# Scale rows by a DRAM write and a broadcast read instead of TensorE transposes

## What was changed

For all tiles but the last, ACT writes the 128 scales of the tile to a row in DRAM (`store_scale`, right after the tile's transposing transfer is issued), and one tile later reads that row back, broadcast to 128 partitions, into `as_s` (`spread_scale`, now on ACT). The read waits until the write has landed. DVE's `scale_out` waits for that read. The transposes of these 15 tiles and the ACT copies of them go, and so does a wait of `lora_a` for the copy. The last tile keeps the transpose and the copy.

```diff
+        scales = nc.dram_tensor("scales", (NT, P), F32, kind="Internal").ap()
...
-            def copy_scale(t):
+            def store_scale(t):
+                act.wait_ge(scale_ready, t + 1)
+                act.dma_start(scales[t:t + 1, :].rearrange("o n -> n o"), a_scale[:, t:t + 1]).then_inc(scale_stored, 16)
+
+            def spread_scale(t):
                 b, j = divmod(t, 2)
-                act.wait_ge(bc_done, t + 1)
+                act.wait_ge(scale_stored, 16 * (t + 1))
                 wait_from(act, scaled_ready, 4 * (b - 1))
-                nc.scalar.copy(as_s[:, b % 2, j, :], pH[:, 2 * P:3 * P]).then_inc(as_copied, 1)
+                act.dma_start(as_s[:, b % 2, j, :], scales[t:t + 1, :].to_broadcast([P, P])).then_inc(as_in, 16)
...
             integer_of(0)
             turn_a(0)
-            copy_scale(0)
+            store_scale(0)
             integer_of(1)
             turn_a(1)
+            spread_scale(0)
+            store_scale(1)
             for b in range(1, NB):
                 t = 2 * b
-                copy_scale(t - 1)
                 if b < LAST:
                     read_even(b + 1)
+                spread_scale(t - 1)
                 integer_of(t)
                 turn_a(t)
-                copy_scale(t)
+                store_scale(t)
...
                     high_of_batch(b + 1)
+                spread_scale(t)
                 integer_of(t + 1)
                 turn_a(t + 1)
-            copy_scale(NT - 1)
+                if b < LAST:
+                    store_scale(t + 1)
+            copy_last_scale()
...
             def scale_out(b, mp):
                 dve.wait_ge(w8_done, 4 * b + mp + 1)
                 wait_from(dve, out_ready, 4 * b + mp - 1)
-                dve.wait_ge(as_copied, 2 * b + 2)
+                dve.wait_ge(as_in, 16 * (2 * b + 2))
...
             def lora_a(b):
                 pe.wait_ge(c_made, b + 1)
-                if b >= 2:
-                    pe.wait_ge(as_copied, 2 * b - 1)
...
                 bank_free(t, 0)
-                product(t, 0, range(0, 2))
-                if b == 1:
-                    spread_scale(0)
-                product(t, 0, range(2, 4))
-                if b > 1:
-                    spread_scale(t - 1)
-                product(t, 0, range(4, KC))
-                if b == 1:
-                    spread_scale(t - 1)
+                product(t, 0, range(KC))
                 lora_b(t, 0)
...
-                product(t + 1, 0, range(0, 2))
-                spread_scale(t)
-                product(t + 1, 0, range(2, 4))
+                product(t + 1, 0, range(0, 4))
```

More of the change, by code:

```diff
@@ L175, in ffn_kernel @@
         a_turned, bc_done, as_copied = sem("a_turned"), sem("bc_done"), sem("as_copied")
+        scale_stored, as_in = sem("scale_stored"), sem("as_in")
         w8_done, scaled_ready, out_ready = sem("w8_done"), sem("scaled_ready"), sem("out_ready")
@@ L459, in cast_h, with copy_last_scale @@
                 nc.scalar.copy(ht[:, b % 2, :], pH[:, 0:2 * P]).then_inc(h_cast, 1)
-            def copy_scale(t):
+            def store_scale(t):
+                act.wait_ge(scale_ready, t + 1)
+                act.dma_start(scales[t:t + 1, :].rearrange("o n -> n o"), a_scale[:, t:t + 1]).then_inc(scale_stored, 16)
+            def spread_scale(t):
                 b, j = divmod(t, 2)
-                act.wait_ge(bc_done, t + 1)
+                act.wait_ge(scale_stored, 16 * (t + 1))
                 wait_from(act, scaled_ready, 4 * (b - 1))
-                nc.scalar.copy(as_s[:, b % 2, j, :], pH[:, 2 * P:3 * P]).then_inc(as_copied, 1)
+                act.dma_start(as_s[:, b % 2, j, :], scales[t:t + 1, :].to_broadcast([P, P])).then_inc(as_in, 16)
+            def copy_last_scale():
+                act.wait_ge(bc_done, 1)
+                wait_from(act, scaled_ready, 4 * (LAST - 1))
+                nc.scalar.copy(as_s[:, LAST % 2, 1, :], pH[:, 2 * P:3 * P]).then_inc(as_copied, 1)
             def turn_a(t):
@@ L791, in scale_tail @@
                 last.then_inc(scaled_ready, 1)
-            dve.wait_ge(as_copied, NT - 1)
+            dve.wait_ge(as_in, 16 * (NT - 1))
             for mp in range(4):
                 scale_tail(0, mp, (pG[0], pG[1], acc[0], acc[1])[mp], 0)
-            dve.wait_ge(as_copied, NT)
+            dve.wait_ge(as_copied, 1)
             for mp in range(4):
@@ L987, in lora_b, with turn_last_scale @@
                                  start=False, stop=True).then_inc(y_done, 1)
[L989 to L993, removed]
+            def turn_last_scale():
+                pe.wait_ge(scale_ready, NT)
+                pe.wait_ge(ht_ready, NB)
+                nc.tensor.transpose(pH[:, 2 * P:3 * P], a_scale[:, NT - 1:NT].to_broadcast([P, P]), ident[:, :]).then_inc(bc_done, 1)
             def by_w8(b, mp):
@@ L1135, in _ @@
             by_w8_tail(0, 3, acc[1])
-            spread_scale(NT - 1)
+            turn_last_scale()
             pe.wait_ge(quant_ready, 2 * NT)
```

## The program it belongs to

```python
def _L1_ffn_ref(x, weight, weight_scale):
    mag = jnp.max(jnp.abs(x), axis=-1, keepdims=True) * CLIP_RATIO
    a_s = jnp.where(mag == 0, 1.0, mag / MAX_QINT)
    a = jnp.clip(jnp.round(x / a_s), MIN_QINT, MAX_QINT).astype(jnp.int8)
    acc = jnp.matmul(a.astype(jnp.int32), weight.T.astype(jnp.int32))
    out = acc.astype(jnp.float32) * a_s * weight_scale.T[None, :, :].reshape(1, 1, -1)
    return out.astype(x.dtype)
...
x = x + _L0_ffn_ref(_L0_cond_ref(x, ...), ...)
x = x + _L1_ffn_ref(_L1_cond_ref(x, ...), ...)
```

## Where the time went without the edit

| | |
|---|---|
| time, median of 3 runs | 350.19 us (346.62 to 350.35) |
| profiled execution, own time | 345.68 us |
| its span | 343.7 us |
| mean granted TensorE clock | 0.977 |
| TensorE matmuls busy | 324.9 us (95%) |
| DVE busy | 148.4 us (43%) |
| GpSimd busy | 92.2 us (27%) |
| ACT busy | 74.6 us (22%) |
| share of the chain that ended last: PE, DVE, DMA, ACT | 87%, 5%, 2%, 1% |

### Profiler output for the unedited kernel

One profiled execution on the slowest core, in us unless ns is written; L12 is line 12 of the kernel. 1 busy time (PEld: TensorE's weight loads), 2 busy tenths in 40 slices (PEclk: granted clock), 3 DMA queues, 4 the chain that ended last, 5 costly groups with the idle time before them and its releaser, 6 DMA issues.

```text
span 343.7 us, 5325 instructions
## 1 busy us (share of the span) xinstructions
PE 324.9 (95%) x2079; PEld 264.4 (77%) x2079; DVE 148.4 (43%) x330; ACT 74.6 (22%) x152; POOL 92.2 (27%) x84
## 2 busy tenths in 40 slices
PE   7599987899699999999999999999999999999994
PEld 7476445688588888888888888888888888888884
DVE  5824376612824181417141724172417241634064
ACT  1002367121412140214011301131112111211010
POOL 3500202201502052205220531153114411441135
PEclk9868999999899999999999999999999999999998
DMA  6999981008331324232423232323242322030314
GB/s 237 264 355 398 388 275 36 0 25 305 110 60 31 122 49 138 47 122 49 128 53 125 46 113 63 132 48 108 62 138 40 102 65 87 15 101 0 92 32 184
DMA packets 32112, 40.77 MB, mean 119 GB/s; under 512 B 18885, under 2 KB 19141, under 8 KB 31960
## 3 DMA queue, kind: packets, MB, share of 16 engines
q1 hardware_dynamic: 14920, 33.88, 29.6%
q10 hardware_dynamic: 17024, 4.46, 6.6%
q0 software_dynamic: 144, 2.10, 1.6%
HBM read 23.85 MB, written 8.39 MB: 94 GB/s over the span
## 4 chain that ended last, share of the span: by engine, by line
PE 87%; DVE 5%; SPq 2%; DMA 2%; issue 1%; ACT 1%; POOL 1%; POOLq 0%; DVEq 0%; ACTq 0%
PE pY L951 16%; PE pY L953 15%; PE pY L952 15%; PE acc L1008 14%; PE pY L840 4%; DMA xst<-in_x_dram 2%; PE pG L928 2%; PE pG L929 2%; PE pY L986 2%; DVE wb_lo L688 2%; PE pG L810 1%; PE acc L951 1%; PE acc L810 1%; PE pG L833 1%; PE pY L962 1%
## 5 line engine op out<-in xcount | busy, mean ns | idle before, releaser
L951 PE MATMUL pY<-wb_hi,x1h 128*128 128x512 f32 x224 | 92.1, 411 | 2.6 <-DVE quant L725 2.6
L953 PE MATMUL pY<-wb_hi,x1h 128*128 128x512 f32 x224 | 88.2, 394 | 0.0
L952 PE MATMUL pY<-wb_lo,x1h 128*128 128x512 f32 x224 | 88.0, 393 | 0.0
L344 POOL TENSOR_TENSOR x1h<-xr,x1h 128x512 fp32r<-128x512 f32 x30 | 39.6, 1340 | 95.2 <-ACT x1h L449 95.2
L351 POOL TENSOR_TENSOR xr<-scaled,xr 128x512 f32<-128x512 f32 x28 | 35.8, 1291 | 105.6 <-DVE scaled L736 105.6
L713 DVE TENSOR_REDUCE mag<-pY 128x1 f32<-128x512 f32 x30 | 20.6, 689 | 78.6 <-PE pY L986 78.6
L951 PEld LDWEIGHTS pY<-wb_hi,x1h 128*128 128x128 f32 x224 | 42.4, 189 | 12.3 <-DVE quant L725 3.0
L1008 PE MATMUL acc<-a_t,w_t 128*128 128x256 bf16 x448 | 51.3, 273 | 0.0
L953 PEld LDWEIGHTS pY<-wb_hi,x1h 128*128 128x128 f32 x224 | 42.5, 190 | 9.6
L1008 PEld LDWEIGHTS acc<-a_t,w_t 128*128 128x128 bf16 x448 | 42.7, 98 | 8.0 <-issue 3.3
L952 PEld LDWEIGHTS pY<-wb_lo,x1h 128*128 128x128 f32 x224 | 42.7, 190 | 7.2
(11 more groups left out here) (171 smaller groups left out, 336.7 us busy)
## 6 DMA issues: line engine op xcount, KB each, us to landing
xr<-in_x_dram SPq DMA_DIRECT2D x16, 512.0 KB, 4.0
out_dram<-xr SPq DMA_DIRECT2D x15, 512.0 KB, 3.1
w_t<-in_W_dram SPq DMA_DIRECT2D x8, 512.0 KB, 15.3
wb_raw<-in_Wb_dram SPq DMA_DIRECT2D x8, 512.0 KB, 13.1
xst<-in_x_dram SPq DMA_DIRECT2D x6, 512.0 KB, 9.1
w_t<-in_W_dram POOLq DMA_DIRECT2D x1, 2048.0 KB, 9.6
lora_r<-b SPq DMA_DIRECT2D x24, 64.0 KB, 2.5
r<-ub SPq DMA_DIRECT2D x21, 64.0 KB, 2.3
```

The source lines that it names most:

```text
L344: nc.gpsimd.tensor_tensor(x1h[:, t % 3, ks, 1, :], xr[(t // 2) % 3][:, t % 2, ks, :], x1h[:, t % 3, ks, 0, :].bitcast(F32), ALU.subtract). ...
L951: nc.tensor.matmul(y_bank(t, half)[:, :], hi, wb_hi[:, k, cols], start=(k == 0), stop=False)
L952: nc.tensor.matmul(y_bank(t, half)[:, :], hi, wb_lo[:, k, cols], start=False, stop=False)
L953: nc.tensor.matmul(y_bank(t, half)[:, :], lo, wb_hi[:, k, cols], start=False, stop=False)
```

## Timing with the edit

Slower: a run takes 8.9% more time than it did.

The changed kernel takes 379.37 us (median of 4 runs, 376.64 to 381.81), against 348.4 us (345.37 to 350.35) for the kernel before in the same runs: a ratio of 1.0895, 95% interval 1.077 to 1.102. It is 31 us slower, where 348.2 us was forecast. Of the 13 runs of the kernel before that go with the first four experiments, two of over 350 us are more than 1.5% above the fastest of them, count as slow, and are left out of its median there, 346.0 us.

A forecast was written before the change was run, and what follows sets the result against it. TensorE, busy for 95% of the span, was taken to bound the kernel. Removing 15 transposes (0.21 + 14 x 0.11 = 1.75 us) from 350.2 us, a little lower for the spread's lower end, gave 348.2 us, range 344.3 to 350.8.

The forecast's parts named there:

- 15 transposes off the stream, 1.75 us: TensorE's stream: 15 of 16 scale transposes leave the chain, 0.21 us for the first, 0.11 each later, 1.75 us gained.
- The read lands late, and DVE's idle time takes it up: DVE's scaling: first multiplication starts 0.5 to 2 us late, absorbed by DVE's 3.26 us idle before ACT's next factor.
- What is added is off the chain if it lands in time: ACT's write and read per tile replace a 0.27 us copy; landing in 2.3 to 2.5 us, they stay off the chain.
- The way to a slower time that was named: Writes or read land over 5 us late per batch, DVE slips, TensorE waits: 356 us; slower by over 1%: 0.09.

The follow-up runs named there:

- the first four experiments: Kernel before plus fifteen writes: 374.17 us; changed kernel with one write: 344.8; kernel before plus writes in 512-byte pieces: 345.41; plus four-byte pieces 512 bytes apart: 348.64.

## Review

### Why the prediction was wrong

**The main cause: 128 four-byte pieces written side by side to DRAM.** The column of scales goes out as 128 pieces of 4 bytes into one stretch of 512 bytes. In the changed kernel this takes a median of 8.1 us to land, and while it is in flight the store of the output lands in a median of 6.6 us instead of 3.1. The next x can be loaded only when the second half of an earlier batch's output is stored, so TensorE waits for x in five batches, 23.3 us in all, and works at the lower clock for a while after four of those waits. With the fifteen writes added to the kernel before, and nothing else, it takes 374.17 us against 346.0 us.

**"15 transposes off the stream, 1.75 us": right, as near as the runs tell.** With the reads but a single write, the kernel takes 344.8 us against 346.0 us, ratio of the means 0.9963 (0.9925 to 1.0, so the times alone do not exclude that nothing was gained). The time from one batch to the next shows it better: 34.41 us instead of 34.68, 0.27 us for two transposes. That is near the 0.11 us that each adds in the chain of waits, and half of what their own rows (270 ns) would give.

**"The read lands late, and DVE's idle time takes it up": right.** With the reads and one write the scaling starts 3.0 us after the even-rows copy instead of 2.03 in five batches, 1.0 us late where 0.5 to 2 were expected, and DVE still has 2.9 us idle before its next factor; in the first batch, where the one slow write is in the way, it is 2.2 us late. In the changed kernel the first batch is worse: the read of tile 1 waits for a write that was issued at 108.16 us and let the read go at 116.39, and DVE sits idle for 7.66 us, until 120.59. Even that hardly reached TensorE, whose next integer product came 19.87 us after the projection (110.11 to 129.98) where it came after 19.54 before.

**"What is added is off the chain if it lands in time": the step that failed.** It asked only who waits for the new transfers, and took 2.3 to 2.5 us for them from rows of 64 KB. It did not ask whose transfers they hold up. The store of the output had no room for that. In the kernel before, the load of x behind it is issued at 169.19 us, takes about 4.0, so lands at some 173.2, and TensorE uses x at 174.50: about 1.3 us to spare. A store that lands in 10.16 us instead of 3.1 overdraws that by 5.8 us, and the wait measured there was 5.71 us. The way to a slower time that was named (the write or the read lands over 5 us late, DVE's factor slips and TensorE waits about 1 us in each of six batches; 356 us) had the slow write right, and its victim and price wrong: in the stretch with the 10.16 us store, that store is issued 6.91 us after the second half's last base matmul (180.89 - 173.98), as before (166.05 - 159.15 = 6.90), so DVE and GpSimd were on time, and each of the five waits was 2.2 to 7.2 us.

**Why the pieces are slow.** The same 128 pieces of 4 bytes land in 1.9 us when they lie 64 bytes or 512 bytes apart, and a batch then takes 34.69 and 34.68 us, as before. Pieces of 512 bytes land in 1.9 us too. Only side by side do they take 8.4 us. The Trainium skill ("DMA: Bandwidth & Descriptors", Specifications) says that below 512 bytes the transfer engine reads, modifies and writes. The runs here do not bear out a cost of small pieces as such; they show one where small pieces lie side by side. Whether such a read and write of the same place is what makes neighbours wait for each other no run shows, nor at which distance between 4 and 64 bytes it ends.

**Why another queue's store suffers.** The writes come from ACT's queue and the stores from SyncE's, and whichever store meets a slow write lands late: with the same slow writes (8.2 us) moved so that they meet the first half's store, that half takes 10 us (issued at 150.35, the load behind it at 160.34), the second half takes 3.1 us again, and the kernel takes 349.41 us with no wait of TensorE for x. The Trainium skill ("DMA: Bandwidth & Descriptors", "Issuing engines are not separate DMA queues") says that transfers of all issuing engines run on the same 16 DMA engines and interleave. The runs bear out that the two queues are not independent, but in the stretch of the changed kernel with the 10.16 us store it was not a share of the engines' time that the store lacked. Its bytes had moved by 184 us (169 GB/s over the 3.1 us from its issue), and from 184 to 191 us no DMA engine was busy (share 0.00, 0 GB/s). What came late was the landing, and that followed the write's: in each of the eleven pairs of a write and the next store from 135 us on, the store landed 0.4 to 4.8 us after the write, and with the writes alone it was 0.4 to 4.2 us after it in each of eleven. What holds a landing back while the engines are idle, no run shows.

**The size of the loss.** From the first store of a second half to the sixth, five batches, the kernel before takes 173.41 us, with TensorE busy throughout, and the changed one 204.36 us, with TensorE busy for 180.34. So of these 31 us 24.0 are idle time of TensorE, 23.3 us of waits for x among them, and 6.9 us are matmuls that take longer: the granted clock is 0.50, the 1.2 GHz level, from 194 to 200 us, behind a wait of 5.71 us, and the integer product there takes 6.03 us instead of 3.67. The other 5.3 us by which the profiled spans differ lie ahead of that first store, and are not shown to come from the change: with the writes 64 bytes apart it was issued as late (136.72 us, where the changed kernel has 136.65). The writes alone make a batch 40.21 us, the whole change 40.87; what the other 0.66 us per batch come from was not tried.

### What to carry to other kernels

A new transfer that nothing waits for can still set the time: look for the transfers that will be in flight beside it, and for the slack of what waits for those. A column of a tile written to DRAM as one row is as many pieces as partitions, side by side; spread them (64 bytes apart was enough here), or place the write where no store with a waiter behind it is in flight. Judge a transfer by its time from issue to landing and not by how busy the DMA engines are: they were idle for 7 of the 10 us that the store took. A landing time is read from a row of the same shape, not of the same or a larger size: here 0.5 KB took 8 us, and a write of 64 KB took 1.9.

### What the runs showed that was not expected

- 128 four-byte pieces to DRAM: 8.4 us to land side by side, 1.9 us at 64 or at 512 bytes apart, 1.9 us for 128 pieces of 512 bytes.
- While the slow write is in flight, a 512 KB store from another queue lands in up to 12.4 us instead of 3.1; in the case of 10.16 us its bytes had moved within 3.1 us of its issue.
- The transposing transfer issued just ahead of such a write can be late too: in the changed kernel one of them landed in 6.6 us against a median of 3.3, and with the writes alone one took 9.3 us against a median of 3.1.
